# Columns of a normalised sequence are turned from loaded rows in the main stage, not written and read back; two copies and a bias product move

**Profiler page.** The page is one execution under the profiler, slowest core; times in us unless marked ns, Lnnn a source line. Parts: engine busy times, 40 slices in busy tenths (PEclk is TensorE's granted clock), DMA queues, the critical chain, the costliest instruction groups (busy, mean ns, idle before and its releaser), DMA issues. The chain is left out here.

```text
span 2569.1 us, 32727 instructions
## 1 busy us (share of the span) xinstructions
PE 2362.7 (92%) x10412; PEld 1776.6 (69%) x10412; DVE 2429.4 (95%) x2092; ACT 1958.2 (76%) x3436; POOL 2200.3 (86%) x1258
## 2 busy tenths in 40 slices
PE   6747999999989999999999999999999999999996
PEld 2315777777767777777777777777777777777775
DVE  5599999999989999999999999999999999999995
ACT  6646787878777878787778788777777878777783
POOL 4325999989989999999999899899988899999996
PEclk9968999999999999999999999999999999999998
DMA  9983455344544444444444444444445344354343
GB/s 338 366 309 122 130 169 143 108 125 98 136 99 136 105 135 101 124 109 110 133 113 129 111 110 125 100 131 116 129 96 144 99 119 121 93 148 99 88 103 54
DMA packets 143768, 342.10 MB, mean 133 GB/s; under 512 B 16784, under 2 KB 101872, under 8 KB 126960
## 3 DMA queue, kind: packets, MB, share of 16 engines
q1 hardware_dynamic: 71728, 239.11, 26.3%
q0 software_dynamic: 70656, 100.70, 21.6%
q10 hardware_dynamic: 1216, 0.23, 0.0%
HBM read 251.89 MB, written 101.71 MB: 138 GB/s over the span
## 5 line engine op out<-in xcount | busy, mean ns | idle before, releaser
L481 POOL TENSOR_TENSOR ysum<-ysum,prod 128x1024 f32<-128x1024 f32 x480 | 1297.8, 2704 | 96.9 <-DVE prod L898 93.7
L889 DVE TENSOR_TENSOR_SCAN bank_x<-decay,bank_x 128x1024 f32<-128x1024 f32 x512 | 1169.8, 2285 | 0.0
L1079 PE MATMUL bank_l<-ext,w_sb 128*128 128x256 f32 x4096 | 965.1, 382 | 29.4 <-ACT og L668 19.6
L1095 PE MATMUL bank_l<-w_sb,hid 128*128 128x256 f32 x4096 | 991.2, 393 | 0.0
L1079 PEld LDWEIGHTS bank_l<-ext,w_sb 128*128 128x128 f32 x4096 | 758.8, 191 | 191.5 <-ACT og L668 32.4
L1095 PEld LDWEIGHTS bank_l<-w_sb,hid 128*128 128x128 f32 x4096 | 767.5, 193 | 162.4 <-issue 38.8
L832 DVE TENSOR_TENSOR bank_x<-du,bank_b 128x1024 f32<-128x1024 f32 x512 | 617.8, 1207 | 55.2 <-PE bank_b L994 55.2
L625 ACT ACTIVATE hid<-bank_l,b_all 128x256 f32<-128x256 f32 x1024 | 430.6, 475 | 295.5 <-PE bank_l L1079 294.9
L616 ACT ACTIVATE decay<-delta,a_sb 128x511 f32<-128x511 f32 x1024 | 640.0, 707 | 1.2
L898 DVE TENSOR_TENSOR prod<-bank_x,c_all 128x1024 f32<-128x1024 f32 x512 | 621.8, 1214 | 0.1
L500 POOL DMA_INDIRECT out<-og,idx_all x256 | 409.3, 1599 | 49.1 <-POOL ysum L481 37.3
(11 more groups left out here) (94 smaller groups left out, 1646.5 us busy)
## 6 DMA issues: line engine op xcount, KB each, us to landing
c_all<-c_rows SPq DMA_DIRECT2D x128, 1024.0 KB, 5.4
w_sb<-in_w SPq DMA_DIRECT2D x32, 1024.0 KB, 8.9
decay<-in_x SPq DMA_DIRECT2D x32, 512.0 KB, 6.5
xn_rows<-decay POOLq DMA_DIRECT2D x32, 512.0 KB, 5.9
xn_cols<-delta SPq DMA_DIRECT2D x32, 512.0 KB, 5.5
xnt<-xn_cols SPq DMA_DIRECT2D x32, 512.0 KB, 6.7
out<-yrow POOLq DMA_DIRECT2D x32, 512.0 KB, 7.1
ex<-xn_rows,idx_all POOLq DMA_INDIRECT x256, 2.8
```

The lines of the kernel that those rows point to most:

```text
L481: nc.gpsimd.tensor_tensor(ysum[:, m % 2], first, prod[:, i], ALU.add).then_inc(sum_done, 1)
L889: nc.vector.tensor_tensor_scan(bank_x[:, s % 2], decay[:, k % 2, i].rearrange("p c t -> p (c t)"), bank_x[:, s % 2], 0.0, ALU.mult, ALU.ad ...
L1079: i = nc.tensor.matmul(bank_l[(q + k) % 2][:, (f % 2) * UT:(f % 2 + 1) * UT], w1_sb[:, e2, hc, f * P:(f + 1) * P], ext[:, k % 2, hc], star ...
L1095: i = nc.tensor.matmul(o, hid[:, (k - 1) % 2, f, c * K:(c + 1) * K], w2_sb[:, le2, f], start=False, stop=(f == FC - 1))
```

**Old kernel.**

| what | before |
|---|---|
| median of 3 runs | 2570.74 us (2570.37 to 2574.43) |
| the profiled execution | 2570.78 us, its span 2569.1 us |
| PE busy | 2362.7 us (92%) |
| DVE busy | 2429.4 us (95%) |
| POOL busy | 2200.3 us (86%) |
| ACT busy | 1958.2 us (76%) |
| `xn_cols` written by SP | 32 transfers of 512 KB, 5.5 us from issue to landing (median) |
| `xnt` loaded from `xn_cols` | 32 transfers of 512 KB, 6.7 us |
| `xn_rows` written by POOL | 32 transfers of 512 KB, 5.9 us |
| x loaded by SP | 32 transfers of 512 KB, 6.5 us |

**Task.**

```python
xn = layernorm(x)                                   # [32, 512, 256]
# selective scan
delta, Bm, Cm = split(xn @ W_deltaBC.T)             # 64, 16, 16 columns
delta = softplus(delta @ W_dt.T + b_dt)             # [32, 512, 256]
h = scan(exp(delta * A), delta * Bm * xn)           # 16 states for each feature, along the tokens
y = sum(h * Cm) + D_param * xn
# experts: each of 8 takes its 128 best tokens of each sequence
Sm = swapaxes(softmax(xn @ Wg.T), 1, 2)
G, I = top_k(Sm, 128)
o = G * (gelu(xn[I] @ W1 + b1) @ W2 + b2)           # 256 -> 1024 -> 256
out = x + y + scatter_add(o, I)
```

**Patch.** The first stage no longer writes `xn_cols`. The columns of the first two sequences are copied from `xtr` to `xnt` within the chip. From the third sequence on SP loads rows of `xn_rows` into a new buffer `xr`; in the first two units of each sequence PE turns them in `bank_t` (eight transposes for a sequence), ACT copies them to `xnt`, and PE waits for these copies before it turns the next chosen tokens. ACT's copy of the middle part (`take_mid`) moves from the middle of the second unit to its end, POOL's low part (`take_lo`) from the second unit to the third, and SP moves the parts in three units and not in one. In the down projection one bias product of 512 columns opens the whole bank, where two of 256 columns opened a half each.

```diff
@@ -82,7 +82,6 @@
 
         xn_rows = nc.dram_tensor("xn_rows", [NB * T, D], F32, kind="Internal").ap()
         c_rows = nc.dram_tensor("c_rows", [NB, N, T], F32, kind="Internal").ap()
-        xn_cols = nc.dram_tensor("xn_cols", [NB, P, HC, T], F32, kind="Internal").ap()
         x_tiles = x.rearrange("b (c p) d -> b p c d", p=P)
         out_rows = out.rearrange("b t d -> (b t) d")
         out_tiles = out.rearrange("b (c p) d -> b p c d", p=P)
@@ -109,6 +108,7 @@
 
         decay = sb("decay", [P, 2, STEPS, HC, T])
         xnt = sb("xnt", [P, 2, HC, T])
+        xr = sb("xr", [P, TC, D])
         delta = sb("delta", [P, 2, HC, T])
         du = sb("du", [P, 2, HC, T])
         skip = sb("skip", [P, HC, T])
@@ -184,7 +184,6 @@
         x_in = [sem(f"x_in{i}") for i in range(4)]
         resid_out = [sem(f"resid_out{i}") for i in range(2)]
         rows_out = [sem(f"rows_out{i}") for i in range(4)]
-        cols_out = [sem(f"cols_out{i}") for i in range(2)]
         stats_done = sem("stats_done")
         mv_done = sem("mv_done")
         vare_done = sem("vare_done")
@@ -210,6 +209,8 @@
         picks_done = sem("picks_done")
 
         xnt_in = [sem(f"xnt_in{i}") for i in range(2)]
+        xr_in = sem("xr_in")
+        xr_tr = sem("xr_tr")
         bc_proj = sem("bc_proj")
         hi_done = sem("hi_done")
         all_done = sem("all_done")
@@ -301,9 +302,9 @@
                     if there(b, NB):
                         held(xn_done, q * ROWS + r - 3)
                         sp.dma_start(xin[:, r % 4], x_tiles[b]).then_inc(x_in[r % 4], 16)
-                    if there(b - 4, NB):
+                    if isinstance(q, int) and b in (4, 5):
                         held(xnt_done, b * 2 - 6)
-                        sp.dma_start(xn_cols[b - 4], xtr[:, r % 2]).then_inc(cols_out[r % 2], 16)
+                        sp.dma_start(xnt[:, b - 4], xtr[:, b - 4]).then_inc(xnt_in[b - 4], 16)
 
             both(rows, NB // ROWS)(sp)
 
@@ -313,10 +314,14 @@
                 sp.dma_start(b2_all[row:row + 1, :].rearrange("p (e d) -> p e d", e=E), part).then_inc(b2_moved, 16)
 
             load_w2(0, 0, 0)
-            for r in range(2):
-                held(cols_out[r], 16 * NB // 2)
-            for b in range(2):
-                sp.dma_start(xnt[:, b], xn_cols[b]).then_inc(xnt_in[b], 16)
+
+            def load_rows(b):
+
+                held(rows_out[b % 4], (b // 4 + 1) * 16)
+                held(xr_tr, (b - 2) * HC)
+                sp.dma_start(xr[:], xn_tiles[b]).then_inc(xr_in, 16)
+
+            load_rows(2)
 
             def residual(part):
 
@@ -327,15 +332,21 @@
             for part in range(4):
                 residual(part)
 
-            def move_parts(nb, par, used):
+            def move_high(nb, par, used):
 
                 held(all_done, nb)
                 sp.dma_start(c_rows[nb - 1], bc_all[BC - N:BC, :]).then_inc(c_out, 16)
                 held(hi_done, nb)
                 held(b_ready, used)
                 sp.dma_start(bcs[0:32, par], bc_hi[64:96, :]).then_inc(hi_moved, 16)
+
+            def move_mid(nb, par):
+
                 held(mid_done, nb)
                 sp.dma_start(bcs[32:64, par], bc_mid[64:96, :]).then_inc(mid_moved, 16)
+
+            def move_low(nb, par):
+
                 held(lo_done, nb)
                 sp.dma_start(bcs[64:96, par], bc_lo[64:96, :]).then_inc(lo_moved, 16)
 
@@ -347,7 +358,9 @@
                 sp.dma_start(c_all[:, u % 2], c_rows[u // SLOTS:u // SLOTS + 1, first:first + STEPS, :]
                              .broadcast_to([P, STEPS, T])).then_inc(c_in[u % 2], 16)
 
-            move_parts(1, 0, 0)
+            move_high(1, 0, 0)
+            move_mid(1, 0)
+            move_low(1, 0)
             load_c(0)
             for part in range(4, HALF // UB):
                 residual(part)
@@ -361,15 +374,15 @@
                     if there(u + 1, NU):
                         load_c(u + 1)
                     if sl == 1 and there(b + 1, NB):
-                        move_parts(b + 2, (m + 1) % 2, b * N)
+                        move_high(b + 2, (m + 1) % 2, b * N)
+                    if sl == 2 and there(b + 1, NB):
+                        move_mid(b + 2, (m + 1) % 2)
+                    if sl == 3 and there(b + 1, NB):
+                        move_low(b + 2, (m + 1) % 2)
+                    if sl == 2 and there(b + 3, NB):
+                        load_rows(b + 3)
                     if sl != 0:
                         continue
-                    if there(b + 2, NB):
-
-                        held(du_done, b + 1)
-                        held(skip_done, b + 1)
-                        held(bc_proj, b + 1)
-                        sp.dma_start(xnt[:, m % 2], xn_cols[b + 2]).then_inc(xnt_in[m % 2], 16)
                     if j == 0:
                         for part in (0, 1):
                             residual(HALF // UB + 2 * m + part)
@@ -485,7 +498,7 @@
                             take_du(b + 2, (m + 1) % 2, (j * 2 + (m + 1) // 2 + 1) * 16)
                         if sl == 1 and i == 0 and there(b, NB) and there(b + 1, NB):
                             take_rest(b + 2)
-                        if sl == 1 and i == 3 and there(b, NB) and there(b + 1, NB):
+                        if sl == 2 and i == 1 and there(b, NB) and there(b + 1, NB):
                             take_lo(b + 2)
                         if i == 0:
                             if there(u + 2, NU):
@@ -548,7 +561,8 @@
                         par = r % 2
                         act.wait_ge(xn_tr, b - 1)
 
-                        wait(act, cols_out[par], (q * (ROWS // 2) + (r - 2) // 2) * 16)
+                        if isinstance(q, int) and b in (4, 5):
+                            act.wait_ge(xnt_in[par], 16)
                         wait(act, logits_done, b - 3)
                         for hc in range(HC):
                             nc.scalar.copy(xtr[:, par, hc], tr_banks[2 * par + hc][:, 0:T]).then_inc(xnt_done, 1)
@@ -625,6 +639,15 @@
                     nc.scalar.activation(hid[:, k % 2, f], bank_l[(pair + k) % 2][:, (f % 2) * UT:(f % 2 + 1) * UT],
                                          ACT.Gelu_apprx_tanh, bias=b1_all[:, expert_of(u) * FC + f:expert_of(u) * FC + f + 1]).then_inc(gelu_done, 1)
 
+            def take_xr(b, par, dt):
+
+                act.wait_ge(xr_tr, (b - 2) * HC + dt + 1)
+                if dt == 0:
+                    act.wait_ge(du_done, b - 1)
+                    act.wait_ge(skip_done, b - 1)
+                    act.wait_ge(bc_proj, b - 1)
+                nc.scalar.copy(xnt[:, par, dt], bank_t[:]).then_inc(xnt_in[par], 16 // HC)
+
             def take_ext(k, nu, used):
 
                 act.wait_ge(ex_tr, nu)
@@ -636,8 +659,6 @@
             nc.scalar.copy(work[:, 1], bank_l[1][:]).then_inc(work_in, 1)
 
             act.wait_ge(a_made, 1)
-            for par in range(2):
-                act.wait_ge(cols_out[par], 16 * NB // 2)
             act.wait_ge(logits_done, NB)
             skip_term(0, 16, 0)
             take_bc(1)
@@ -676,8 +697,8 @@
                             take_yrow(0, b * 2 - 1, b * 16 - 16)
                         if pair == 1 and sl == 3 and there(b, NB) and there(b + 1, NB):
                             skip_term((m + 1) % 2, (j * 2 + (m + 1) // 2 + 1) * 16, b * N + 1)
-                        if pair == 1 and sl == 1 and there(b, NB) and there(b + 1, NB):
-                            take_mid(b + 2)
+                        if pair == 0 and sl < HC and there(b, NB) and there(b + 2, NB):
+                            take_xr(b + 2, m % 2, sl)
                         if pair == 2 and there(u + 1, NU):
                             take_ext(k + 1, u + 2, u * 4)
                     if sl == 2 and there(b, NB) and there(b + 1, NB):
@@ -694,6 +715,7 @@
                         if sl == 0:
                             take_bc(b + 2)
                         if sl == 1:
+                            take_mid(b + 2)
                             take_z(b + 2, (m + 1) % 2, 0)
                     if sl == 3 and there(b - 1, NB):
                         take_yrow(1, b * 2, b * 16 - 16)
@@ -980,6 +1002,13 @@
                                                 ex[:, k % 2, i, hc * P:(hc + 1) * P], ident[:])
                 o.then_inc(ex_tr, 1)
 
+            def turn_rows(b, dt):
+
+                pe.wait_ge(xr_in, (b - 1) * 16)
+                for c in range(TC):
+                    o = nc.tensor.transpose(bank_t[:, c * P:(c + 1) * P], xr[:, c, dt * P:(dt + 1) * P], ident[:])
+                o.then_inc(xr_tr, 1)
+
             def y_rows(par, half):
 
                 for c in (2 * half, 2 * half + 1):
@@ -1045,8 +1074,17 @@
                         if q == 0 and sl == 3 and there(b - 1, NB):
                             pe.wait_ge(sum_done, b * N)
                             y_rows((m - 1) % 2, 0)
+                        if q == 1 and sl < HC and there(b, NB) and there(b + 2, NB):
```

(17 more changed lines are left out.)

**Estimate beforehand.** The prediction took DMA, then ACT, to bound the first stage and DVE the main stage, with DVE's one wait coming from a chain through ACT and PE. 2571 - 23 - 38 = 2510 us, within 2484 to 2548.

**Outcome.** New time over old: 0.9736, so faster.

| | before | after |
|---|---|---|
| median | 2570.61 us (2570.37 to 2574.43, 4 runs) | 2503.66 us (2501.47 to 2505.63, 4 runs) |
| ratio, 95% interval | | 0.9736 [0.9719, 0.9753] |
| first scan of DVE starts | 205.88 us | 201.36 us |
| last scan starts | 2537.90 us | 2470.09 us |
| from the first to the last scan | 2332.0 us | 2268.7 us |

Between the two profiled executions the gain is 4.5 us ahead of the main stage and 63.3 us within it (2332.0 - 2268.7). The start of the first scan is the less steady of the two: five kernels with the same first stage as the kernel after put it at 197.98 to 201.36 us, and two with that of the kernel before at 205.88 and 208.42 us.

What follows compares the result with a forecast made beforehand.

Steps and rivals of the forecast that it cites:

- main cause: Main stage, once a sequence: ACT waits for POOL's remainder (123.4 us), PE behind it (62.0 us), DVE behind PE (55.2 us).
- Both terms of the sum: Minus 23 us ahead of the main stage and minus 38 us in it, taken from 2571 us.
- The main stage, predicted -38 us: Main stage: the later copy removes the head of DVE's wait chain, winning 38 of 55 us.
- the discount: Main stage: only 38 of 55 us counted, as POOL's slack is 73.8 us and PE is busy 957 of 1000.
- The first stage, predicted -23 us: First stage: without the column write a sequence moves two times 512 KB, not three; minus 23 us in all.
- the pace: First stage: ACT sets 3.2 us a sequence against 4.2 under DMA; about 23 sequences gain 1 us each.
- The two PE terms: Main stage, PE: eight transposes cost 36 us in all, the single bias product returns perhaps half of 67.2 us; nearly cancelling.
- the row load costs nothing: Main stage: the row load replaces a column load of the same size at DMA share 0.45, costing nothing.
- The other side: Main stage: turned rows make PE, ACT and `bank_t` wait, about 2.5 us a sequence; about 2590 us; slower had 0.08.

**Why the prediction was right, and where its terms were off.**

The prediction named 2510 us; the kernel took 2503.66 us, a ratio of 0.9736 [0.9719, 0.9753]. Direction and main cause were right. Both terms of the sum missed, by 25 us one way and 18 us the other, so that the total came within 7 us of the forecast is partly luck.

**The main cause.** The prediction read a chain from the waits of before: ACT stands 123.4 us for POOL's remainder, PE 62.0 us behind it, DVE 55.2 us behind PE, once in a sequence. That is what the runs show. With ACT's copy of the middle part alone back in its old place the kernel took 2550.11 us, and its main stage lost 47.9 of the 63.3 us won; with the copy steps alone moved in the kernel before it took 2509.94 us against 2573.18 us, and its main stage, 2268.6 us, was that of the full change. Moving that one small copy (0.6 us of work) out from between two gelus is the gain.

**A link that the prediction did not name.** PE's gap of about 1.9 us at the bias product made it late, and in 12 sequences its granted clock also fell to the lower level for 3.4 or 6.8 us in or right behind the gap: 16 products that took 3.72 us otherwise took 5.41 us. DVE's waits after the 8th state occur in just those 12 sequences and are 23.9 of the 55 us. With the copy moved there is no such gap, and from 300 to 2450 us not one stretch at the lower level, in the full change and in the kernel before with the copy steps alone moved. With ACT's copy alone put back in the full change there are six, and DVE waits after the 8th state in six sequences.

**The main stage, predicted -38 us, measured -63.3 us.** The step that failed is the discount: "I count 38 of the 55", because POOL's slack of 73.8 us was little more than the gain and PE was busy 957 of 1000 us. Neither engine took anything back. DVE works 1000 of 1000 us now, so all of its waits went. POOL waits 5.1 us for products where it waited 70.3 us (300 to 2400 us), and keeps pace. PE went to 988 of 1000 us, and with the second bias product back to 992, and DVE still did not wait. A busy PE was thus a weak sign of a limit here: 4264 matmuls filled 957 us before, and 4502 filled 992 with the second product. The Trainium skill, "Perfetto Trace Analysis", section "Identifying the Most-Contended Engine", says that the busy share of matmuls is no good measure of how near TensorE is to its peak, and names the busy share of the weight loads among those to use instead. This trace agrees so far: the weight loads were busy 736 of 1000 us before and 765 with the second product, far from full. DVE's waits all stood at the same three states of a sequence, and here they were the gain in full. About 8 us came on top of the 55. They belong to the same 70 waits: those 70 states took 63.4 us more than 70 times 4.44 us, and the 441 others took 4.44 us each, as in the kernel after. A scan of 2.28 us is followed by the next instruction 2.19 us after its start when nothing holds it, so a wait costs this overlap too, which is not recorded as idle time.

**The first stage, predicted -23 us, measured -4.5 us.** Two steps of this term failed. The first is the pace, "about 23 sequences gain 1 us each". In the first 100 us DVE began 109 statistics and not 97, four to a sequence, so a sequence took 3.7 us and not 4.1: 0.45 us gained, not 1. When the last sequence reached DVE, the lead was 13.0 us. The estimate took ACT's busy share for its floor (3.2 us a sequence), but from 50 to 100 us ACT was busy 40 of 50 us, and DMA's share was still 0.94 at 316 GB/s: no engine was full, and each sequence passes from one to the next in a ring of four buffers. Which of these links sets the pace was not isolated.

The second is what the prediction did not look for. SP works through its program in order, and the last column writes had kept four copies of x to the output waiting until 150 us. Without these writes the copies start at 117 us, crowd the last row writes and make ACT wait 8.1 us for a free buffer and DVE 10.1 us. With these copies held until the rows were written, ACT's wait vanished and DVE's was 1.6 us, as before the change, and the kernel took 2495.94 us against 2504.84 us for the full change with two bias products, which has the same first stage and was timed beside it. So some 9 of the 13 us were won and lost again. The 4.5 us themselves are one pair of executions: between the kernel with the copy steps alone moved and the full change with two bias products, timed on one chip, the first scan came 9.8 us earlier and the medians differ by 5.1 us. SP and POOL started the two kinds of transfer. The Trainium skill, "DMA: Bandwidth & Descriptors", section "Issuing engines are not separate DMA queues", says that transfers run on the same 16 engines and interleave, whichever engine started them; by that rule a copy from SP can delay a write from POOL. The trace agrees: between 110 and 150 us the row writes took 13.0 us to land (median) in the full change and 3.9 us with the copies held.

**The two PE terms, predicted to cancel.** The eight transposes for a sequence cost the 1.2 us that were priced, the single bias product saved 0.17 us a unit, or 0.7 us a sequence, so they cancel only in part. Neither moved the time: with two bias products the main stage took 2268.7 us, with one 2268.7 us, and 2268.6 us without the transposes. With the copy moved, PE's time is not what DVE waits for.

**The change in the title.** Turning the rows alone, with the copies and the bias as before, gave a ratio of 0.9909 [0.9884, 0.9933]: 7.9 us ahead of the main stage and 17.5 us within it. In the full change nearly all of these 17.5 us are no longer visible, since they are part of the same waits that the moved copy removes. Full change and moved copy alone differ by 2503.66 to 2509.94 us, with ratio intervals that overlap. The prediction said that the row load costs nothing, and it does not; that it would spare DVE waits was not foreseen. The waits it spared are those with the low clock: 2 such stretches were left of 12, and the ten waits that went with the others make up 17.2 of the 17.5 us. PE's gap was mostly 1.45 us there and not 1.9; why it is shorter, and whether that is what kept the clock up, stays open.

**The other side.** The feared loss, PE, ACT and `bank_t` waiting on each other in two more units, did not show: PE's matmuls wait for ACT 0.6 us in total from 300 to 2400 us, and the copies from `bank_t` to `xnt` have no idle time ahead of them. The price put on it was also added up wrongly: a main stage that loses 40 us more than the first stage wins gives 2611 us; about 2590 us is what a loss of 40 us less the 23 us won gives.

**What to carry to other kernels.**

Where an engine with 97% busy time has its few waits at the same place of every period, follow that wait back to its head before counting busy shares: here the head was a 0.6 us copy on an engine that was idle a fifth of the time, placed where it had to wait between two orders that the matmuls needed. A small step whose input comes late belongs behind the work that others wait for, as long as its own consumer still has time. And a gap on PE may cost more than its length: look at the granted clock and at the time of the matmuls right behind it.

When a transfer is taken out of an in-order queue, look at what stood behind it. It will start earlier, and may meet transfers that it never met before.

**What the runs showed of the hardware that was not expected.**

PE's granted clock fell to 0.5 for a few microseconds after gaps as short as 1.9 us, in a stretch in which PE was busy 957 of 1000 us. It did not after every such gap: in the kernel before it fell in 12 sequences, with the later copy in none.

On an engine that never idles the recorded durations drift away from its pace. DVE's groups of scans in the kernel after, from 300 to 500 us and from 2200 to 2400 us:

```profile
L911 DVE TENSOR_TENSOR_SCAN bank_x<-decay,bank_x 128x1024 f32<-128x1024 f32 x46 | 105.3, 2289 | 0.0
```

```profile
L911 DVE TENSOR_TENSOR_SCAN bank_x<-decay,bank_x 128x1024 f32<-128x1024 f32 x46 | 110.9, 2410 | 0.0
```

The timeline of that second stretch begins so:

```profile
2199.27 2.40 DVE L911 TENSOR_TENSOR_SCAN bank_x<-decay,bank_x 128x1024 f32<-128x1024 f32 x1
2201.47 1.32 DVE L854 TENSOR_TENSOR bank_x<-du,bank_b 128x1024 f32<-128x1024 f32 x1
2202.58 1.33 DVE L920 TENSOR_TENSOR prod<-bank_x,c_all 128x1024 f32<-128x1024 f32 x1
2203.71 2.41 DVE L911 TENSOR_TENSOR_SCAN bank_x<-decay,bank_x 128x1024 f32<-128x1024 f32 x1
```

The mean scan grows from 2289 to 2410 ns in the same run, and 46 are begun in 200 us in both stretches; scans start 4.44 us apart throughout (2203.71 - 2199.27), and the records overlap the next instruction more and more. In the kernel before, where DVE waits once in a sequence, the mean is 2283 ns early and 2285 ns late. So a longer mean did not mean a slower instruction here. Pace has to be read from the starts, or from the busy time of the group of all three, not from the mean of one.

POOL's low part (a subtraction of 96 x 512) took 1693 ns in the second unit and 1166 ns in the third. With ACT's copy alone put back, so that POOL's step stayed late, it took 1156 ns, with all three copy steps put back 1636 ns. The same instruction took almost half as much again in the one place of the loop as in the other; what beside it makes the difference was not looked for. It set no time here.
